# Cross attention and mixture of experts: products twelve blocks behind the scores, residual loads in halves, row factors moved in the sync queue

## The edit

The delays behind the scores become 9, 10 and 12 blocks for high part, low part and products. The scalings of both halves of head h - 2 stand in blocks 2 and 6 of head h. The residual is loaded in two halves with a semaphore each, and the adds move to blocks 0 (second half of head h - 3) and 4 (first half of head h - 2). Row factors are sent and read in the sync queue between the gathers, with a semaphore for each half, and the queue's own wait for `s_pv` is gone. Several preparations of the next head move by one block or more.

```diff
-    LAG = 10
+    LAG = 12
+    LOW_LAG = 10
+    HIGH_LAG = 9
...
-        def load_residual(h):
-            sp.dma_start(x_res[:], x[rows_of(h), :]).then_inc(s_res_in, 16)
+        def load_residual(h, b):
+            half = slice(b * BANK, (b + 1) * BANK)
+            sp.dma_start(x_res[:, half], x[rows_of(h), half]).then_inc(s_res_in[b], 16)
...
         # sync queue, slot
             if not first:
                 gather(h - 1, n - JB, 1, 1 - parity)
-                send_gain(h - 1, 0)
+            if not (known and h < 3):
+                store_x1(h - 3, 1)
+            if not first:
+                send_gain(h - 1, 1)
+                spread_gain(h - 1, 0)
+            if last:
+                load_first(n)
+            gather(h, n, 0, parity)
             if not (known and h < 2):
                 store_x1(h - 2, 0)
-            if last:
-                load_first(n)
-            if not (known and h < 2):
-                sp.wait_ge(s_pv, n - JB)
-            if not first:
-                spread_gain(h - 1, 0)
-            if not first:
-                send_gain(h - 1, 1)
-            if not (known and h < 2):
-                store_x1(h - 2, 1)
-            gather(h, n, 0, parity)
+            send_gain(h, 0)
             if not first:
                 spread_gain(h - 1, 1)
...
         # GpSimd, slot
-                low_probs(quarter_in(h, n, j, parity, LAG - 1))
-                if j == 1 and not last:
+                low_probs(quarter_in(h, n, j, parity, LOW_LAG))
+                if j == 0 and not (isinstance(h, int) and h < 3):
+                    add_residual(h - 3, 1)
+                if j == 2 and not last:
                     low_keys(h + 1, 1 - parity)
-                if j == 3:
+                if j == 3 and not last:
+                    scale_of_queries(h + 1, 1 - parity)
+                if j == 4 and not early:
+                    add_residual(h - 2, 0)
+                if j == 6 and not last:
+                    low_queries(h + 1, 1 - parity)
+                if j == 7:
                     low_values(h, parity)
-                    if not early:
-                        add_residual(h - 2, 1)
-                if j == 2 and not last:
-                    scale_of_queries(h + 1, 1 - parity)
-                if j == 5 and not last:
-                    low_queries(h + 1, 1 - parity)
-                if j == 7 and not first:
-                    add_residual(h - 1, 0)
...
         # ScalarE, slot
-                if j == 0 and not first:
-                    gains(h - 1, 0)
-                if j == 4 and not first:
+                if j == 3 and not first:
                     gains(h - 1, 1)
-                high_probs(quarter_in(h, n, j, parity, LAG - 2))
-                if j == 0 and not last:
+                if j == 7:
+                    gains(h, 0)
+                high_probs(quarter_in(h, n, j, parity, HIGH_LAG))
+                if j == 1 and not last:
                     high_keys(h + 1, n + JB, 1 - parity)
-                if j == 2:
+                if j == 1 and not first:
+                    act.wait_ge(s_vlo, h)
+                    load_v(h)
+                if j == 6:
                     high_values(h, n, parity)
-                    if not first:
-                        load_v_native(h, parity)
-                if j == 3 and more:
+                if j == 4 and more:
                     act.wait_ge(s_klo, h + 2)
                     load_k(h + 2)
-                if j == 4 and more:
+                if j == 5 and more:
                     act.wait_ge(s_q32, h + 2)
                     load_x(h + 2)
-                if j == 5 and not last:
-                    act.wait_ge(s_vlo, h + 1)
-                    load_v(h + 1)
                 if j == 5 and not first:
                     if not (known and h < 2):
-                        act.wait_ge(s_added, h * 2 - 2)
-                    load_residual(h - 1)
-                if j == 3 and not last:
+                        act.wait_ge(s_pv, n - JB)
+                    load_v_native(h, parity)
+                if j == 6 and not first:
+                    if not (known and h < 2):
+                        act.wait_ge(s_added, h * 2 - 3)
+                    load_residual(h - 1, 0)
+                if j == 2 and not (known and h < 2):
+                    if not (known and h < 3):
+                        act.wait_ge(s_added, h * 2 - 4)
+                    load_residual(h - 2, 1)
+                if j == 4 and not last:
                     queries(h + 1, 1 - parity)
                     high_queries(h + 1, n + JB, 1 - parity)
...
         # VectorE, slot
-                if j < 2 and not last:
+                if j in (2, 6) and not early:
+                    scale_attended(h - 2, n - 2 * JB, j // 4)
+                if j == 2 and not first:
+                    inverse_sums(h - 1, 1, 1 - parity)
+                if j == 6:
+                    inverse_sums(h, 0, parity)
+                if j in (0, 1) and not last:
                     statistics(h + 1, 1 - parity, j)
-                if j == 2 and not last:
+                if j == 3 and not last:
                     variance(h + 1, 1 - parity)
-                if j == 2 and not early:
-                    scale_attended(h - 2, n - 2 * JB, 1)
-                if j == 3 and not first:
-                    inverse_sums(h - 1, 1, 1 - parity)
-                if j == 6 and not first:
-                    scale_attended(h - 1, n - JB, 0)
-                if j == 7:
-                    inverse_sums(h, 0, parity)
...
```

More of the change, by code:

```diff
@@ L146, in attention @@
     s_x_in, s_k_in, s_v_in, s_vn_in = sem("s_x_in"), sem("s_k_in"), sem("s_v_in"), sem("s_vn_in")
-    s_res_in = sem("s_res_in")
+    s_res_in = [sem(f"s_res_in{b}") for b in range(2)]
     s_pre = shared["s_pre"]
@@ L159, in attention @@
     s_pv = shared["s_pv"]
-    s_inv, s_gain, s_gain_out = sem("s_inv"), sem("s_gain"), sem("s_gain_out")
-    s_gain_in, s_scaled, s_added = sem("s_gain_in"), sem("s_scaled"), shared["s_added"]
+    s_inv, s_gain = sem("s_inv"), sem("s_gain")
+    s_gain_out = [sem(f"s_gain_out{b}") for b in range(2)]
+    s_gain_in = [sem(f"s_gain_in{b}") for b in range(2)]
+    s_scaled, s_added = sem("s_scaled"), shared["s_added"]
     s_x1, s_const = shared["s_x1"], shared["s_const"]
@@ L187, in over_heads @@
         slot(0, 0, 0, True, False)
-        slot(1, JB, 1, False, False)
-        with eng.Fori(1, heads // 2 - 1) as pair:
+        for h in range(1, 4):
+            slot(h, h * JB, h % 2, False, False)
+        with eng.Fori(2, heads // 2 - 1) as pair:
             slot(pair * 2, pair * (2 * JB), 0, False, False)
@@ L229, in send_gain @@
             sp.dma_start(scratch[bass.ds(h * 2 + half, 1), :].rearrange("a (p j) -> (a p) j", p=P),
-                         gain[half][:]).then_inc(s_gain_out, 16)
+                          gain[half][:]).then_inc(s_gain_out[half], 16)
         def spread_gain(h, half):
-            sp.wait_ge(s_gain_out, (h * 2 + half) * 16 + 16)
+            sp.wait_ge(s_gain_out[half], h * 16 + 16)
             sp.dma_start(gain_row[half][:], scratch[bass.ds(h * 2 + half, 1), :].rearrange("a n -> (a n)")
-                         .partition_broadcast(P)).then_inc(s_gain_in, 16)
+                          .partition_broadcast(P)).then_inc(s_gain_in[half], 16)
         def store_x1(h, b):
@@ L250, in slot @@
             known = isinstance(h, int)
-            more = not (known and h + 2 >= heads)
             if not first:
                 gather(h - 1, n - JB, 1, 1 - parity)
-                send_gain(h - 1, 0)
+            if not (known and h < 3):
[6 more added lines that the diff above has]
+            gather(h, n, 0, parity)
             if not (known and h < 2):
                 store_x1(h - 2, 0)
-            if last:
-                load_first(n)
-            if not (known and h < 2):
-                sp.wait_ge(s_pv, n - JB)
-            if not first:
-                spread_gain(h - 1, 0)
-            if not first:
-                send_gain(h - 1, 1)
-            if not (known and h < 2):
-                store_x1(h - 2, 1)
-            gather(h, n, 0, parity)
+            send_gain(h, 0)
             if not first:
@@ L292, in sync @@
             sp.dma_start(tile, dram).then_inc(shared["s_w1_high"][k], 16)
-        send_gain(h - 1, 1)
         store_x1(h - 2, 1)
-        load_residual(h - 1)
+        load_residual(h - 1, 1)
         spread_gain(h - 1, 1)
@@ L335, in add_residual @@
             pool.wait_ge(s_scaled, h * 2 + b + 1)
-            if b == 0:
-                pool.wait_ge(s_res_in, h * 16 + 16)
+            pool.wait_ge(s_res_in[b], h * 16 + 16)
             if not (isinstance(h, int) and h == 0):
@@ L379, in gpsimd @@
         for j in range(JB):
-            low_probs(quarter_in(h, n, j, 0, LAG - 1))
+            low_probs(quarter_in(h, n, j, 0, LOW_LAG))
+            if j == 0:
+                add_residual(h - 3, 1)
+            if j == 1:
```

(39 more changed lines are left out.)

## What the kernel has to compute

```python
def _L0_xattn_ref(q, k, v, gamma):
    ...
    qk = jnp.einsum('bhdq,bhdl->bhql', qh, kh) * scale
    sm = jax.nn.softmax(qk, axis=-1)
    ret = jnp.einsum('bhql,bhdl->bhdq', sm, vh)
    ...
    return gamma * ret

x = x + _L0_xattn_ref(_layernorm(x, axis=-1), ctx_2048, ctx_2048, L0_xattn_gamma)
x = x + _L0_ffn_ref(_layernorm(x, axis=-1), ...)
```

## The kernel as it stood

| | before |
|---|---|
| median of 3 runs | 1671.72 us |
| the profiled execution's own time | 1674.71 us |
| its span in the profile | 1672.9 us |
| TensorE busy (PE) | 1568.3 us, 94% |
| VectorE busy (DVE) | 993.9 us, 59% |
| ScalarE busy (ACT) | 765.2 us, 46% |
| GpSimd busy (POOL) | 716.2 us, 43% |
| mean granted TensorE clock | 0.991 |

### Profiler output for the unedited kernel

One profiled execution on the slowest core, in us unless ns is written; L12 is line 12 of the kernel. 1 busy time (PEld: TensorE's weight loads), 2 busy tenths in 40 slices (PEclk: granted clock), 3 DMA queues, 4 the chain that ended last, 5 costly groups with the idle time before them and its releaser, 6 DMA issues.

```text
span 1672.9 us, 21715 instructions
## 1 busy us (share of the span) xinstructions
PE 1568.3 (94%) x6496; PEld 1159.6 (69%) x6496; DVE 993.9 (59%) x1290; ACT 765.2 (46%) x1222; POOL 716.2 (43%) x523
## 2 busy tenths in 40 slices
PE   5999999999999999989868999999999999999999
PEld 3666666666666666666546787877878787787877
DVE  7888888888988888888755432323323232332312
ACT  5676767767777677776653312122121212212120
POOL 3888888878888888887751000000000000000000
PEclk9999999999999999999988999999999999999999
DMA  5899898998989989899785021120302122030302
GB/s 174 265 286 288 262 298 285 279 290 265 298 284 279 289 266 299 278 272 280 249 270 196 0 101 51 70 81 19 132 0 100 50 69 81 15 135 0 101 1 76
DMA packets 119962, 294.18 MB, mean 176 GB/s; under 512 B 26240, under 2 KB 31360, under 8 KB 119936
## 3 DMA queue, kind: packets, MB, share of 16 engines
q1 hardware_dynamic: 97904, 229.87, 42.9%
q10 hardware_dynamic: 22032, 63.97, 12.8%
HBM read 125.87 MB, written 33.69 MB: 95 GB/s over the span
## 4 chain that ended last, share of the span: by engine, by line
PE 52%; POOL 12%; issue 11%; DMA 9%; SPq 6%; DVE 5%; ACT 4%; ACTq 1%; POOLq 0%; DVEq 0%
PE scores L954 21%; PE scores L997 11%; PE attended L1015 11%; POOL pt_lo L331 8%; SPq L223 5%; DMA x_res<-in_x 5%; DMA pt<-pb 3%; PE scores L543 3%; PE spare L1034 2%; DVE pb L606 2%; PE attended L565 2%; DVE neg_max L597 2%; POOL k_lo L314 2%; POOL x_out L340 2%; ACT q L435 1%
## 5 line engine op out<-in xcount | busy, mean ns | idle before, releaser
L331 POOL TENSOR_TENSOR pt_lo<-pt,pt_hi 128x512 fp32r<-128x512 f32 (+1 forms) x256 | 400.4, 1565 | 123.8 <-ACT pt_hi L403 123.4
L427 ACT ACTIVATE probs<-scores,neg_max 128x1024 f32<-128x1024 f32 x256 | 284.6, 1112 | 207.2 <-DVE neg_max L597 206.7
L597 DVE TENSOR_REDUCE neg_max<-scores 128x1 f32<-128x1024 f32 x256 | 312.7, 1221 | 105.6 <-PE scores L543 104.7
L606 DVE STREAM_TRANSPOSE pb<-probs 128x1024 f32<-128x1024 f32 x256 | 316.3, 1236 | 7.8 <-DMA pt<-pb 4.9
L879 POOL TENSOR_TENSOR rstd<-var_eps,minus_half 128x1 f32<-128x1 f32 x28 | 17.2, 614 | 609.7 <-DVE var_eps L1080 609.7
L543 PE MATMUL scores<-k_hi,q_hi 128*128 128x512 f32 x512 | 237.8, 545 | 21.4 <-ACT probs L427 12.1
L565 PE MATMUL attended<-pt_hi,v_hi 128*128 128x512 f32 x320 | 141.0, 440 | 77.1 <-POOL pt_lo L331 76.2
L403 ACT ACTIVATE pt_hi<-pt 128x512 fp32r<-128x512 f32 (+1 forms) x256 | 186.6, 729 | 45.9 <-DMA pt<-pb 45.8
L898 ACT ACTIVATE hidden<-scores,b_col 128x512 f32<-128x512 f32 x64 | 44.2, 690 | 351.4 <-PE scores L954 351.4
L954 PE MATMUL scores<-nt_hi,w_hi 128*128 128x512 f32 x512 | 200.9, 392 | 2.5 <-DVE w_lo L1105 2.5
L954 PE MATMUL scores<-nt_lo,w_hi 128*128 128x512 f32 x512 | 200.3, 391 | 0.0
(11 more groups left out here) (95 smaller groups left out, 2640.4 us busy)
## 6 DMA issues: line engine op xcount, KB each, us to landing
pt<-pb SPq DMA_DIRECT2D x512, 256.0 KB, 4.9
gain_row<-gains SPq DMA_DIRECT2D x64, 256.0 KB, 4.7
x<-x_out SPq DMA_DIRECT2D x64, 256.0 KB, 5.8
first_n<-x SPq DMA_DIRECT2D x32, 512.0 KB, 3.8
result<-x SPq DMA_DIRECT2D x64, 256.0 KB, 3.8
out<-result SPq DMA_DIRECT2D x64, 256.0 KB, 2.0
x_res<-in_x ACTq DMA_DIRECT2D x31, 512.0 KB, 7.0
k_raw<-in_ctx ACTq DMA_DIRECT2D x30, 512.0 KB, 5.4
```

The lines of the kernel that those rows point to most:

```text
L331: nc.gpsimd.tensor_tensor(pt_lo[2 * parity + half][:, :, keys, :], pt[2 * parity + half][:, :, keys, :], as_f32(hi[half][q][:]), ALU.subtr ...
L427: nc.scalar.activation(probs[j % 2][:], scores[j % 2][:], ACT.Exp, bias=neg_max[:, j:j + 1], accum_out=row_sum[b][:, j:j + 1]).then_inc(s_ ...
L597: nc.vector.tensor_reduce(neg_max[:, j:j + 1], scores[j % 2][:], AX_X, ALU.max, negate=True).then_inc(s_max, 1)
L606: nc.vector.transpose(pb[half][:, :, j % HALF, :], probs[j % 2][:]).then_inc(s_blocks, 1)
```

## Timing with the edit

Change in run time: -4.1%.

The changed kernel takes 1602.65 us (median of 4 runs, 1601.68 to 1604.13) against 1671.45 us: ratio 0.9589, 95% interval 0.9572 to 0.9605, 68.8 us faster. The profiled execution took 1601.68 us, with a span of 1599.7 us at a mean granted clock of 0.994.

What follows compares the result with a forecast made beforehand. The prediction took small waits among nearly full engines, chiefly TensorE's for pt_lo, to bound the attention loop. It summed 1671.7 - 23 (loop) + 2 (tail) = 1651 us, range 1632 to 1670.

Steps and rivals of the forecast that it cites:

- The loop ends on small waits, not on one engine: Attention stage, roughly the first 860 us: TensorE 93%, VectorE 86%, DMA 91 to 92% busy, so small waits end the head loop.
- The ceiling: Steady loop of some 740 us: removing TensorE's whole pt_lo wait, 27.7 of 400 us, would gain 51 us at most.
- A little under half of the ceiling: Loop over heads: 23 us gained, since a loop shorter by 7% puts DMA near 98% and lengthens landings.
- The residual load stands behind TensorE's wait: Chain in the head loop: x_res load 6.63 us, x_out 1.30, pt_lo 2.38; earlier halves should remove GpSimd's 10.2 us wait.
- The extra blocks of distance: Head loop: one more block, about 3.2 us, before pt_hi is read from a gather, and one between pt_lo and its products.
- The tail: After the last scores: two more blocks of products stand behind them, about 2 us lost.
- The way to slower: Next x_raw load moves from block 4 to 5; VectorE stalls 0.5 us over 30 heads, 1687 us; slower had chance 0.10.

## Looking back

### Why the prediction was wrong: the direction held, the size was a third of it

**Where the 68.8 us came from.** The main cause is that TensorE's waiting for the low parts of the gathered probabilities went (48.2 us of recorded idle time between 60 and 740 us before, none after), because their chain (gather, high part, low part, product) got room at each link and the sync queue stopped standing in front of it. Put back step by step, by the ratios to the kernel before times 1671.5 us:

| kernel | ratio | step | TensorE idle for low parts, 60 to 740 us |
|---|---|---|---|
| before | 1 | | 48.2 us |
| all of the change but lags and sync queue's order | 0.9876 | 20.7 us | 45.9 us (in the slowest of its five executions) |
| and the queue's order | 0.9778 | 16.4 us | 29.5 us |
| and products at 12 blocks, not 10, scalings two blocks later | 0.9662 | 19.4 us | none |
| and high and low parts at 9 and 10, not 8 and 9 | 0.9589 | 12.2 us | none |

The three lags together carry 31.6 us and the order of the work 37.1 us. The last step has its own wait: with high and low parts at 8 and 9, ScalarE stood 58.6 us waiting for gathers and TensorE 15.8 us for its exponentials, in the changed kernel none and 2.0 us. The steps belong to this order of putting them in; in another order they would come out otherwise, as the parts tried alone on the kernel before show: the residual in early halves took 1674.95 us, the values' split moved off GpSimd's fullest block 1670.97 us, both with an earlier row factor 1672.64 us, none clear of the kernel before, which took 1673 to 1676 us beside them.

**The loop ends on small waits, not on one engine (said first): right.** TensorE rose from 93% to 98.6% busy with the same work, and with the residual's wait of 21.2 us removed alone GpSimd waited 19.6 us more for ScalarE.

**The ceiling, 27.7 us of waiting in 400 us times 740 us of loop, 51 us: too low.** The gain in the loop was 66.3 us, over the ceiling. The idle time is not all that a wait costs. Matmuls overlap: in an undisturbed row one starts 0.23 us after the other, while each is recorded as 0.39 us or more. And behind a wait the weights are loaded only when the matmul starts, not during the one before, so the next start comes late too. Two starts of a product in the kernel before, the first behind a wait, the second without one (idle time and releaser in brackets):

```profile
444.83 0.61 PE L543 MATMUL scores<-k_hi,q_lo 128*128 128x512 f32 x2
445.53 0.19 PEld L565 LDWEIGHTS attended<-pt_hi,v_hi 128*128 128x128 f32 x1 [0.51 <-POOL pt_lo L331]
445.53 0.50 PE L565 MATMUL attended<-pt_hi,v_hi 128*128 128x512 f32 x1
...
445.87 0.39 PE L565 MATMUL attended<-pt_lo,v_hi 128*128 128x512 f32 x1
...
448.12 0.62 PE L543 MATMUL scores<-k_hi,q_lo 128*128 128x512 f32 x2
448.34 0.19 PEld L565 LDWEIGHTS attended<-pt_hi,v_hi 128*128 128x128 f32 x1
448.57 0.40 PE L565 MATMUL attended<-pt_hi,v_hi 128*128 128x512 f32 x1
...
448.81 0.39 PE L565 MATMUL attended<-pt_lo,v_hi 128*128 128x512 f32 x1
```

The matmul at 445.53 has only 0.09 us of idle time ahead of it in the record, though its weight load waited 0.51 us, and the next one started 0.34 us behind it, not 0.24. So a wait is better measured from start to start. Over 25 heads (650.7 us before), the time from the last matmul of the scores to the first of the product was 0.54 us on average before and 0.23 after (200 times), and from there to the next 0.27 and 0.23 us (249 times). That is 72.6 us more before than after, of which 46.7 were recorded as idle. It makes 0.11 us of every us of loop, against 0.07 in the prediction, and over 740 us a ceiling of some 82 us. Not all of it was gained: the changed kernel does these heads in 596.9 us, 53.8 less, as some 19 us came back between the matmuls of the scores, where TensorE now waits for GpSimd's q_lo and ScalarE's exponentials. The trace had the larger figure in a row too: the weight loads' wait for pt_lo, 82.0 us between 60 and 740 us, stood beside the 48.2 us of the matmuls.

**A little under half of the ceiling, 23 us, since DMA would come near 98% and landings lengthen: wrong.** This is the larger part of the miss. The loop is 8.2% shorter by block and the DMA share only 0.94 and 0.95: it did not grow in step with the traffic, which rose by 9%. Landings did lengthen (x_raw from 5.3 to 7.1 us, v_nat from 4.8 to 7.6), but nobody waited for these, since each had blocks of slack; ScalarE's 18.9 us in 400 for the gathers went to none, and only VectorE, whose transposes write where a gather reads, waited more for gathers (8.3 us, 0.4 before). A longer landing costs only where its reader stands close.

**The residual load stands behind TensorE's wait (x_res 6.63 us in the chain): wrong as a cause.** The chain did pass through it. Yet loading it in halves six blocks ahead gave 0.9995 (0.9980 to 1.0010) on the kernel before, and two blocks ahead in the changed kernel gave 1603.37 us, no loss. The chain names one of several paths of almost equal length. (The load's distance also grew for the first half alone: the second half was already loaded six blocks before its add.) The extra blocks of distance, the other half of the argument, were right: with the old lags the changed kernel takes 1637.29 us.

**Left out of the sum: the sync queue.** It works in order. Before, it sent the first half's row factor and waited for that write to land (70.0 us in 680) before it read it back; then it waited for ScalarE to make the second half's factor (43.2 us), sent it, and only then came to the next gather. Those gathers started 2.2 to 3.5 us after the last transpose that they need, in all 26 heads. One of them (timeline of the kernel before):

```profile
359.30 1.23 DVE L606 STREAM_TRANSPOSE pb<-probs 128x1024 f32<-128x1024 f32 x1
360.57 0.35 SPq L234 DMA_DIRECT2D gain_row<-gains  x1
361.47 0.29 ACT L463 ACTIVATE gain<-inv_sum,gamma_col 128x4 f32<-128x4 f32 x1
361.92 0.33 SPq L229 DMA_DIRECT2D gains<-gain  x1
362.95 3.02 SPq L223 DMA_DIRECT2D pt<-pb  x3
```

The transpose ends at 360.53, the first factor's write has landed by 360.57, and the last thing that holds the gather is ScalarE's second factor, ready at 361.76. The write's landing was thus the larger wait in sum, but the last one in only 2 heads of 26. It takes over when the second factor is made a block earlier, as in the change: with all of the change but the lags and the queue's order, the queue waited 50.1 us for the write and 0.5 us for the factor, and the gathers started 1.1 us late (median). The new order, which sends a factor long before it is read, has none of the wait for the write, its gathers start 0.03 us behind their transpose, and it gained 16.4 us. The Trainium skill, DMA: Bandwidth & Descriptors, section Anatomy of one DMA — SWDGE (gpsimd) path, says that a semaphore wait is done by the issuing sequencer, before dispatch. The trace agrees: while the sync queue waits for the write it issues nothing, and its next transfer goes out 0.02 us after the landing.

**The tail, 2 us lost: wrong in sign.** It gained 6.7 us. Before, the last pt_lo stood in GpSimd's order behind an add that waited for the last residual load, issued late by the sync queue (timeline of the kernel before; idle time and releaser in brackets):

```profile
870.65 0.52 SPq L215 DMA_DIRECT2D x_res<-in_x  x1
...
879.09 1.26 POOL L340 TENSOR_TENSOR x_out<-x_res,scaled 128x512 f32<-128x512 f32 x1 [12.65 <-DMA x_res<-in_x]
880.31 2.34 POOL L331 TENSOR_TENSOR pt_lo<-pt,pt_hi 128x1024 fp32r<-128x1024 f32 x1
...
882.70 0.79 PE L565 MATMUL attended<-pt_hi,v_hi 128*128 128x512 f32 x1 [13.24 <-POOL pt_lo L331]
```

The change puts that add behind the last low part; TensorE's 13.24 us there became 0.38 us. Part came back at the start of the mixture, where TensorE waits 8.8 us for w_lo (2.5 us before).

**The way to slower, VectorE stalled on x_raw: did not happen.** Its landing grew to 7.1 us, within the blocks that it had.

**What stays open.** What makes up the first step of 20.7 us isn't settled. It holds the tail and the new places of the adds, scalings and preparations on GpSimd, ScalarE and VectorE; parts of it tried alone moved nothing. The earlier row factor alone made the kernel before slower (1704.98 us). The new lags alone on the kernel before were not run.

### What to carry to other kernels

In a software pipeline whose engines are all near their limits, price a removed wait by the time from one start to the next, not by the recorded idle time; and don't discount the gain because a shared resource gets fuller unless a reader stands close behind its transfers. Give the links of the chain slack together: single waits taken out of the tight loop gave nothing here, or made it slower. In an in-order DMA queue, put other transfers between sending a value and reading it back, and ask of each wait in it whether the next transfer is held by it or by the one behind it.

### What the runs showed of the hardware

Starting a gather earlier made the kernel slower. With the row factor one block earlier in the old kernel, the gathers on the sync queue started 1.0 us after their transpose and not 2.9, and the 512 KB residual load on ScalarE's queue went out behind their first 256 KB transfers instead of just ahead of them. It landed after 9.1 us, not 7.0, GpSimd waited 68.4 us for it (21.2 before), and the kernel took 1704.98 us (1.0187). The Trainium skill, DMA: Bandwidth & Descriptors, section Issuing engines are not separate DMA queues, says that transfers started by different engines run on the same 16 DMA engines and interleave; the longer landing in this trace agrees. That the residual was what lost the time is likely, not shown by itself: with its halves issued six blocks ahead, and the values moved too, the loss was gone (1672.64 us).

Moving a gather ahead of other work in the queue's order need not start it earlier. With the gather of the first half put ahead of the second row factor in the old kernel, it still started 3.1 us late (median), held by the wait for the first factor's landing, and the kernel took 1719.88 us (1.0280).
